# Eight of sequence 0's sixteen state units move from the last stage of a three-block kernel into its front

**Trace summary.** How to read it: one execution, slowest core, us unless ns; L and a number is a source line. 1 busy time by engine, 2 the same in 40 slices (tenths; PEclk the granted TensorE clock), 3 DMA queues, 4 the chain that set the end, 5 groups by cost and what they waited for, 6 DMA issues and landing times.

```text
span 395.3 us, 3904 instructions
## 1 busy us (share of the span) xinstructions
PE 341.9 (86%) x1172; PEld 174.4 (44%) x1180; DVE 333.0 (84%) x506; ACT 222.6 (56%) x347; POOL 251.1 (64%) x181
## 2 busy tenths in 40 slices
PE   0899999999999997799987857688879878789997
PEld 0443667777667432233332432233435334325366
DVE  6797897584577972889999999989999999999672
ACT  2589888854324988257543444558535576344511
POOL 4543472341224002389999988999979999799510
PEclk9999999999999997589999999999989999999999
DMA  8200000000000006033324331333433344413001
GB/s 264 106 0 1 2 0 2 2 2 0 0 2 1 0 16 171 21 112 106 96 65 132 108 111 52 103 106 113 117 91 81 90 126 129 108 53 106 0 2 53
DMA packets 17574, 26.17 MB, mean 66 GB/s; under 512 B 1801, under 2 KB 6418, under 8 KB 17554
## 3 DMA queue, kind: packets, MB, share of 16 engines
q1 hardware_dynamic: 16210, 24.79, 21.5%
q10 hardware_dynamic: 1344, 1.14, 0.9%
HBM read 24.61 MB, written 1.31 MB: 66 GB/s over the span
## 4 chain that ended last, share of the span: by engine, by line
PE 43%; DVE 23%; POOL 13%; issue 12%; ACT 7%; DMA 1%; POOLq 0%; DVEq 0%; SPq 0%; ACTq 0%
DVE SCR L1196 13%; PE PS L315 8%; PE PS L322 8%; POOL SCR L1387 5%; DVE SCR L1184 5%; ACT PS L874 4%; POOL XI L1387 3%; POOL SCR L1402 3%; PE PS L406 3%; PE PS L411 3%; PE PS L554 2%; PE PS L523 2%; PE PS L369 2%; PE PS L370 2%; PE PS L309 2%
## 5 line engine op out<-in xcount | busy, mean ns | idle before, releaser
L1196 DVE TENSOR_TENSOR_SCAN SCR<-PS,SCR 128x1024 f32<-128x1024 f32 x64 | 144.7, 2276 | 1.2 <-POOL SCR L1402 1.2
L874 ACT ACTIVATE PS<-DT,nega 128x511 f32<-128x511 f32 x128 | 83.0, 681 | 87.2 <-DVE SCR L1196 86.8
L1387 POOL TENSOR_TENSOR SCR<-SCR,PP 128x1024 f32<-128x1024 f32 x43 | 101.1, 2359 | 14.3 <-DVE SCR L1196 14.3
L554 PE MATMUL PS<-SCR,eye 128*128 128x512 f32 x176 | 86.5, 616 | 9.2 <-POOL SCR L1387 7.6
L1184 DVE TENSOR_TENSOR SCR<-DU,PS 128x1024 f32<-128x1024 f32 x48 | 57.5, 1198 | 6.0 <-PE PS L523 6.0
L1402 POOL TENSOR_TENSOR SCR<-DU,XI 128x512 f32<-128x512 f32 x32 | 40.7, 1273 | 27.3 <-DMA XI<-bc_rows 27.3
L554 PEld LDWEIGHTS PS<-SCR,eye 128*128 128x128 f32 x176 | 33.0, 196 | 45.1 <-issue 30.4
L1387 POOL TENSOR_TENSOR XI<-SCR,PP 128x1024 f32<-128x1024 f32 x20 | 47.3, 2368 | 3.5 <-DVE SCR L1196 3.5
L554 PE MATMUL PS<-XI,eye 128*128 128x512 f32 x80 | 38.0, 598 | 1.6 <-POOL XI L1387 1.2
L1311 POOL TENSOR_SCALAR rstd<-moments 128x4 f32<-128x4 f32 x19 | 4.4, 233 | 43.7 <-DVE moments L977 43.0
L1317 POOL TENSOR_TENSOR rstd<-rstd,power 128x4 f32<-128x4 f32 (+1 forms) x19 | 24.9, 1311 | 1.6
(11 more groups left out here) (175 smaller groups left out, 581.2 us busy)
## 6 DMA issues: line engine op xcount, KB each, us to landing
PP<-bc_rows SPq DMA_DIRECT2D x64, 256.0 KB, 3.2
XI<-bc_rows SPq DMA_DIRECT2D x16, 256.0 KB, 3.3
out_dram<-X SPq DMA_DIRECT2D x3, 256.0 KB, 3.7
ffn_int<-in_ffn_dram ACTq DMA_DIRECT2D x1, 576.0 KB, 7.4
X<-in_x_dram SPq DMA_DIRECT2D x2, 256.0 KB, 3.7
X<-in_x_dram ACTq DMA_DIRECT2D x2, 256.0 KB, 5.2
sel<-in_sel_dram SPq DMA_DIRECT2D x1, 512.0 KB
att<-in_att_dram SPq DMA_DIRECT2D x1, 256.0 KB, 6.8
```

The lines of the kernel that those rows point to most:

```text
L554: last = mm(bank_y[:, h, :], ident, term_ring[n % TERMS][:, h, :], start=False, stop=(n % NS == NS - 1), skip_group_check=True)
L874: last = activation(decay_ring[n % 2][:, h, 1:T], DT[g][:, h, 1:T], ACT.Exp, scale=nega[:, NS * h + s:NS * h + s + 1])
L1196: ve.tensor_tensor_scan(flat(state_ring[r]), flat(decay_ring[r % 2]), flat(drive_ring[r]), 0.0, ALU.mult, ALU.add).then_inc(scanned, 1)
L1387: gp.tensor_tensor(term_ring[n % TERMS], state_ring[r], c_ring[r].unsqueeze(1).to_broadcast([P, DH, T]), ALU.mult).then_inc(weighed, 1)
```

**Timings so far.**

| | before |
|---|---|
| median of 3 runs | 397.02 us |
| profiled execution | 397.05 us, span 395.3 us |
| busy TensorE / VectorE / ScalarE / GpSimd | 341.9 / 333.0 / 222.6 / 251.1 us |
| scans of the stage (L1196) | 64, 2.276 us each |
| GpSimd's products with C (L1387) | 43 + 20, 2.36 us each |
| front: first drive input made by VectorE | 149.71 us |
| stage: first drive starts | 156.59 us |

**Computes.**

```python
xz = xn @ in_proj_w                       # 128 -> 2 x 256
xi, z = jnp.split(xz, 2, axis=-1)
xc = silu(conv4(xi) + conv_b)             # causal, 4 taps, per channel
dbc = xc @ x_proj_w                       # dt (8), B (16), C (16)
dt = softplus(dbc[..., :8] @ dt_proj_w + dt_proj_b)
A = -jnp.exp(A_log)                       # 256 channels x 16 states
# for t in sequence:
h = exp(dt_t[..., None] * A) * h + (dt_t * u_t)[..., None] * b_t[:, None, :]
y = einsum('bds,bs->bd', h, c_t)          # sum over the 16 states
# then
y = (y + xc * D_skip) * silu(z)
x = x + y @ out_proj_w
```

**Modification.** Units 0 to 7 of sequence 0 are worked in the front, with buffers that are free there. GpSimd makes all eight drives and the products with C; units 0 to 5 are written to six places of their own, 6 and 7 are added by GpSimd to the places of 0 and 1. The six sums and the opening of the y bank (skip weights times xc of sequence 0) stand in TensorE's front list. Decays use the PSUM pair of sequence 0. So that sequence 0 gets there early, all engines' front lists are put in another order, and its FFN and Mamba projections come ahead of the other sequences'. The convolution now reads its taps from PSUM rather than from a copy, and the gate's projection comes before the input's. The stage works units 8 to 63; its first decays wait each for their own PSUM pair, the first drive for the third dt, and VectorE does the first scan between the first and second drive.

```diff
+EARLY = 8
+ACCS = 6
+        early_drive, early_state = [tiles(0, 0), tiles(0, 2)], [tiles(0, 4), tiles(0, 6)]
+        early_decay_pair, early_sum = PS[0], [DU[q][:] for q in range(1, B)] + [XI[q][:, :, 0:T] for q in range(1, B)]
...
+            for n in range(EARLY):                     (queue of DMAs)
+                load_row(n, 0, n)
+                load_c(n)
...
+            def begin_early(_):                        (TensorE)
+                pe.wait_ge(skip_set, 1)
+                pe.wait_ge(scanned, EARLY)
+                for h in range(DH):
+                    mm(PS[0][:, h, :], skip[h], XC[0][:, h, :], start=True, stop=False, skip_group_check=True)
+            def early_total(k):
+                if k + ACCS < EARLY:
+                    pe.wait_ge(added_early, k + 1)
+                else:
+                    pe.wait_ge(weighed, k + 1)
+                for h in range(DH):
+                    last = mm(PS[0][:, h, :], ident, early_sum[k][:, h, :], start=False, stop=False, skip_group_check=True)
+                last.then_inc(y_summed, 1)
...
+                    (first_down, 2), (gates, 1), (first_down, 3), (inputs, 1), (turn4, 2), (gates, 2), (turn4, 3),
+                    (inputs, 2), (gates, 3), (x_projection, 1), (inputs, 3), (dt_late_half, 1), (x_projection, 2),
+                    (dt_first_half, 1), (dt_late_half, 2), (dt_first_half, 2), (begin_early, 0), (early_total, 2),
+                    (early_total, 3), (early_total, 4), (early_total, 5), (x_projection, 3), (early_total, 0),
+                    (dt_late_half, 3), (dt_first_half, 3), (early_total, 1)):
                 step(unit)
...
+            def early_decay(n):                        (ScalarE)
+                act.wait_ge(zeros_early, 1)
+                if n >= 1:
+                    act.wait_ge(scanned, n)
+                for h in range(DH):
+                    last = activation(early_decay_pair[:, h, 1:T], DT[0][:, h, 1:T], ACT.Exp, ...)
+                last.then_inc(decayed, 1)
...
             def begin_conv(q):
                 act.wait_ge(xi_out, q + 1)
-                activation(XI[q][:, :, 3:T + 3], PS[q][:], ACT.Copy)
...
+            def early_scan(n):                         (VectorE)
+                dve.wait_ge(driven_apart, n + 1)
+                dve.wait_ge(decayed, n + 1)
+                if 2 <= n < 2 + ACCS:
+                    dve.wait_ge(weighed, n - 1)
+                ve.tensor_tensor_scan(flat(early_state[n % 2]), flat(early_decay_pair), flat(early_drive[n % 2]), 0.0,
+                                      ALU.mult, ALU.add).then_inc(scanned, 1)
...
+                    (third_stats, 3), (hidden2, 1), (normalise3, 3), (first_drive_input, 0), (add_first_ffn, 1),
+                    (fourth_stats, 1), (early_scan, 0), (hidden0, 2), (normalise4, 1), (hidden1, 2), (hidden0, 3),
+                    (early_scan, 1), (hidden1, 3), (hidden2, 2), (early_scan, 2), (hidden2, 3), (add_first_ffn, 2),
+                    (fourth_stats, 2), (early_scan, 3), (add_first_ffn, 3), (fourth_stats, 3), (normalise4, 2),
+                    (early_scan, 4), (normalise4, 3), (convolve, 1), (early_scan, 5), (convolve, 2), (early_scan, 6),
+                    (early_scan, 7), (convolve, 3)):
...
+            clear(0)
             dve.wait_ge(du_first, 1)
-            for n in range(NS * B):
+            drive(EARLY)
+            clear(1)
+            for n in range(EARLY, NS * B):
...
-                if n % RING != APART:
+                if n % RING != APART and n > EARLY + 2:
                     drive(n)
-                if n >= 1:
+                if n > EARLY:
                     scan(n - 1)
+                if EARLY < n <= EARLY + 2:
+                    drive(n)
...
+            def early_drive_product(n):                (GpSimd)
+                pool.wait_ge(du_first, 1)
+                pool.wait_ge(b_loaded[n % 2], 16 * (n // 2 + 1))
+                if n >= 2:
+                    pool.wait_ge(scanned, n - 1)
+                gp.tensor_tensor(early_drive[n % 2], DU[0][:], b_ring[n % 2].unsqueeze(1).to_broadcast([P, DH, T]),
+                                 ALU.mult).then_inc(driven_apart, 1)
+            def early_weigh(n):
+                pool.wait_ge(scanned, n + 1)
+                pool.wait_ge(c_loaded[n % RING], 16 * (n // RING + 1))
+                dst = early_sum[n] if n < ACCS else early_state[n % 2]
+                gp.tensor_tensor(dst, early_state[n % 2], c_ring[n % RING].unsqueeze(1).to_broadcast([P, DH, T]),
+                                 ALU.mult).then_inc(weighed, 1)
+            def early_add(n):
+                gp.tensor_tensor(early_sum[n % ACCS], early_sum[n % ACCS], early_state[n % 2], ALU.add).then_inc(added_early, 1)
...
+                    (early_drive_product, 0), (root4, 1), (early_drive_product, 1), (after_normalise4, 1),
+                    (early_weigh, 0), (early_drive_product, 2), (early_weigh, 1), (early_drive_product, 3),
+                    (early_weigh, 2), (root4, 2), (early_drive_product, 4), (root4, 3), (early_weigh, 3),
+                    (after_normalise4, 3), (early_drive_product, 5), (early_weigh, 4), (early_drive_product, 6),
+                    (early_weigh, 5), (early_drive_product, 7), (early_weigh, 6), (early_add, 6), (early_weigh, 7),
+                    (early_add, 7)):
```

More of the change, by code:

```diff
@@ L42 @@
 TERMS = 6
+EARLY = 8
+ACCS = 6
 SMALL = 5
-SPLIT_FROM = 4
+SPLIT_FROM = 8
 EPS = 1e-5
@@ L54, with drive_number, row_number, summed @@
 NVEC = ALOG + DH * NS
+def drive_number(n):
+    return APART * ((n - EARLY) // RING) + n % RING
+def row_number(i):
+    return EARLY + i - EARLY // RING
+def summed(n):
+    return n - EARLY + 1 + ACCS
 def last_ffn(q, j, m=0):
@@ L220, in build @@
         dt_made, du_first, du_made = (sem(n) for n in ("dt_made", "du_first", "du_made"))
-        zeros_set, b_spread, decayed, driven, driven_apart, scanned, weighed, y_summed = (
-            sem(n) for n in ("zeros_set", "b_spread", "decayed", "driven", "driven_apart", "scanned", "weighed",
+        zeros_early, added_early, zeros_set, b_spread, decayed, driven, driven_apart, scanned, weighed, y_summed = (
+            sem(n) for n in ("zeros_early", "added_early", "zeros_set", "b_spread", "decayed", "driven", "driven_apart", "scanned", "weighed",
                              "y_summed"))
@@ L263, in _, with store_rows @@
             sp.dma_start(sel[:], sel_in[:, 0:NS, :]).then_inc(loaded_s, 16)
-            for q in QS:
+            def store_rows(q):
                 sp.wait_ge(rows_taken, q + 1)
@@ L276, in load_b, with load_row, load_c @@
                     sp.wait_ge(bc_stored[g], 16)
[L277 to L282, removed]
-            for n in range(NS * B):
+                load_row(row_number(i), g, s)
+            def load_row(k, g, s):
+                if k >= 2:
+                    sp.wait_ge(driven_apart, k - 1)
+                sp.dma_start(b_ring[k % 2], bc_rows[g][s:s + 1, :].to_broadcast([P, T])).then_inc(b_loaded[k % 2], 16)
+            def load_c(n):
                 g, s = divmod(n, NS)
@@ L287, in _ @@
                 sp.dma_start(c_ring[n % RING], bc_rows[g][NS + s:NS + s + 1, :].to_broadcast([P, T])).then_inc(c_loaded[n % RING], 16)
+            store_rows(0)
+            sp.wait_ge(conv_done, 1)
+            sp.wait_ge(bc_stored[0], 16)
+            sp.wait_ge(out_diff, B)
+            sp.wait_ge(kept_diff, B)
+            sp.wait_ge(added_diff, B)
+            for n in range(EARLY):
+                load_row(n, 0, n)
+                load_c(n)
+            for q in QS[1:]:
+                store_rows(q)
+            load_b(EARLY // RING)
+            for n in range(EARLY, NS * B):
+                load_c(n)
                 if n % RING == 0 and n + RING < NS * B:
@@ L416, in first_down, with gates, inputs @@
                      [tile(q, 4 + j) for j in range(HJ)]).then_inc(down_first, 1)
-            def inputs(q):
+            def gates(q):
                 pe.wait_ge(loaded_s, 16 * SMALL)
                 pe.wait_ge(xn_made, q + 1)
+                mm(PA[q], inp[:, 2 * P:3 * P], tile(q, 2), start=True, stop=True)
+                mm(PB[q], inp[:, 3 * P:4 * P], tile(q, 2), start=True, stop=True).then_inc(z_out, 1)
+            def inputs(q):
+                pe.wait_ge(z_silu, q + 1)
                 mm(PA[q], inp[:, 0:P], tile(q, 2), start=True, stop=True)
                 mm(PB[q], inp[:, P:2 * P], tile(q, 2), start=True, stop=True).then_inc(xi_out, 1)
[L424 to L427, removed]
             def x_projection(q):
-                pe.wait_ge(z_silu, q + 1)
                 pe.wait_ge(xc_made, q + 1)
@@ new lines, in _ @@
+                    (receptance_product, 0), (value_product, 2), (added, 2), (key_product, 3), (numerator, 0),
+                    (receptance_product, 1), (value_product, 3), (receptance_product, 2), (att_output, 0), (added, 3),
```

(124 more changed lines are left out.)

110 lines of the change are left out of this document (36 added, 74 removed).

**Outcome.** The edit cost 1.4% of the run time.

The changed kernel takes 402.98 us, median of 4 runs (400.22 to 406.08), against 396.92 us for the kernel before (396.71 to 398.82): ratio 1.0139, 95% interval 1.0105 to 1.0173. The four went with TensorE's mean granted clock: 400.22 us at 0.961, 402.77 at 0.953, 403.19 at 0.949 and 406.08 at 0.945. In two of the kernels further down one execution each fell into a slower state (401.97 and 397.53 us) and is left out of the median.

The account below looks back on a forecast made before the run. TensorE was taken to limit the front, VectorE and GpSimd to be nearly full in the stage. Stage -25.6 us, later first scan +6.5 (sum -19), new stalls +6: 397 - 19 + 6 = 384 us, 8 in 10 between 375 and 396.

Parts of the forecast that it names:

- faster: Whole kernel: a time below the 397 us before, chance 0.82; within 0.5% had 0.06, slower 0.12.
- The prediction's own sum: Whole kernel: 25.6 us less in the stage, first scan 6.5 later, 6 of new stalls: 397 - 19 + 6 = 384.
- Taking eight units out shortens the stage by 25.6 us: Stage: 205.2 us for 64 units is 3.2 us a unit, so eight units fewer save 25.6 us.
- TensorE's list is full and ends 12 us later, for six totals and the opening: Front: seven pieces at 1.72 us add 12.0 us, moving the list's end from 153.35 to near 165.4 us.
- 6 us of new stalls: Front: in-order VectorE scans wait for 2.36 us GpSimd products, with normalisations for TensorE behind them; 6 us taken.
- The early units' own cost in the front: Front: 12.0 us more TensorE; 18.2 us of scans fit VectorE's free time, GpSimd's 42.5 us chain just fits.
- The stage opens better, its first scan 2.2 us after TensorE's list: Stage opening: no wait for a second drive, first scan near 167.6 against 161.11 us, 6.5 us later.
- Slower way named: 402 us: Front: GpSimd pairs show 3 us per early unit on TensorE's path, half clock in gaps, over 24 us; slower 0.12.

**Why the prediction was wrong.**

Predicted were 384 us (375 to 396) and "faster"; measured were 402.98 against 396.92 us. The main cause of the outcome is that the front's new order and its new pieces, without any early unit, already cost 15 to 16 us: with both in place and all 64 units in the stage, the kernel took 413.7 us against 397.2. The eight early units then earned 10.7 us of it back, too little to reach the kernel before. (The lists of that run were made for the early units, so 16 us may overstate what an order with sequence 0 ahead has to cost.)

The prediction's own sum puts it in the same place. By it the early units were to gain 25.6 us in the stage and to cost 12.0 us of TensorE and 6 us of stalls, 7.6 us net, and the stage's new opening was to gain 5.5 us more, as 12.0 us of list were to delay the first scan by 6.5 only. The early units gained 10.7 us, 3.1 more than that; order and pieces, which were to gain 5.5 us, cost 16.4. So the 19 us between forecast and result lie in order and pieces.

| step, profiled executions | first scan of the stage, us | span, us |
|---|---|---|
| before | 161.1 | 395.3 |
| + convolution from PSUM, gate first, new opening of the stage (old lists) | 165.0 (+3.9) | 402.7 (+7.4) |
| + sequence 0 ahead in all lists | 172.6 (+7.7) | 410.4 (+7.7) |
| + eight early units = the change | 185.4 (+12.8) | 398.4 (-12.0) |

- *Taking eight units out shortens the stage by 25.6 us.* Right: from the first scan to the last one of the chain it shrank from 206.5 us (new order, no early unit) to 181.7 us, 24.8 us. The working had one slip: the scan read as the last one of the stage is the third from the end (in the kernel before, three scans run back to back from 363.99 to 370.63 us), so its 64 scans took 209.5 us, not 205.2, and eight units are 26.2 us.
- *TensorE's list is full and ends 12 us later, for six totals and the opening.* This step failed, and with it the forecast. It took the list as a sum of products whose order is free, and so put the cost of the new order and of the new pieces at nothing: with the new pieces in the old order, and no early unit, the kernel took 405.0 us, 7.4 more than before, and with sequence 0 ahead as well 413.7, another 8.7. In the kernel before, four sequences went through the last steps of the front side by side, and TensorE was busy 93.05 of 94 us. With sequence 0 ahead, the last sequence's chain of dependent steps (normalise, turn, gate, Silu, input, convolution, Silu, x projection, dt) stands at the end with little else to do. The last normalisation ahead of it began at 127.6 us before, at 128.1 with the new pieces in the old lists, at 140.3 with the new order and no early unit and at 146.1 in the changed kernel. From 137 to 169 us of the kernel with the new order and no early unit, TensorE waited six times for one step of another engine, 9.5 us together, the longest 4.76 us; after that wait a pair of records took 2.08 us that had taken 1.13 before it. In the changed kernel, TensorE was busy 112 of the 123 us from 60 to 183 us.
- *6 us of new stalls, because scans in VectorE's list wait for GpSimd's products, with normalisations for TensorE behind them.* Its size stays open, as no run took GpSimd's products out of the front. Shortening all eight scans to 16 elements gave no gain (402.5 us), so their length alone doesn't cost; their waits were still there. The trace of the changed kernel shows a stall of a kind that was not named: a small operation of VectorE ahead of the last normalisation took 1.45 us instead of 0.16 and ended with a product of GpSimd (146.13 and 146.11 us), and this normalisation began at 146.1 us against 140.3 without early units.
- *The early units' own cost in the front.* Priced at 12.0 us of TensorE, it measured 12.8 us of first scan; that the two agree is luck, for it isn't made of totals alone. Totals of one column (10.3 us of TensorE gone) brought the first scan 2.9 us forward and the time 6.8 us down. ScalarE's table loads, which the prediction had not seen, cost 2.5 us of first scan and 4.6 us of time: early decays with the function of their neighbours dropped 10 loads of 1.28 us. Both cuts together brought 5.4 us of first scan and 394.0 us of time, against 397.6 for the kernel before; by time that is 9.0 us of the some 14 that the early units cost in the front (24.8 us out of the stage, 10.7 gained). The Trainium skill, ScalarE: Activation LUTs, Table sets: the hidden batching unit, advises to batch activation calls by set rather than by function; the trace agrees that alternating costs loads, with 26 after against 11 before. For most of the rest a trace alone speaks: with both cuts in place, the last two early scans and a wait of 1.50 us between them stood ahead of the last convolution, which began at 162.6 us instead of 156.9 without early units. No run moved them.
- *The stage opens better, its first scan 2.2 us after TensorE's list.* The first scan came 2.5 us after it (182.9 to 185.42). But the opening then lost more: the first eight scans took 26.1 us from first to eighth start, 22.2 before. The kernel with the old lists and no early unit lost the same there (25.8 us), so this comes with the new opening, not with the early units.
- *Slower way named: 402 us, by GpSimd's pair of products showing on TensorE's path with the clock halved in the gaps.* The time was right by luck. TensorE did fall to half clock (0.54 from 165.2 to 168.9 us), but the cause was another: without any early unit, and so without any such pair, the kernel was slower still.

**What to carry to other kernels.**

TensorE's list was full here because of its order: when work of one strand is pulled ahead in such a list, ask what is left to overlap the last strand's chain of dependent steps, and price that before the work that is moved. Take the order alone as an experiment, without the work it was made for; here it cost more than the whole change. Where several chains are nearly as long, a cut in one only shows the next: shortening the scans gained nothing, yet with the table loads and the totals cut it was the scans that stood ahead of the last convolution. An engine that has time to spare (ScalarE) can still lose it to table loads if a second function is laid between calls of a first.

**What the runs showed of the hardware.**

VectorE's smallest operations waited for GpSimd's products. The factor of a normalisation, 4 elements per partition, took 0.16 us (median) before and at most 0.17 us, but 1.19 and 1.45 us in two places of the changed kernel. The VectorE timeline of the changed kernel:

```profile
121.75 1.19 DVE L1044 TENSOR_SCALAR factor<-rstd 128x4 f32<-128x4 f32 x1
...
144.68 1.45 DVE L1044 TENSOR_SCALAR factor<-rstd 128x4 f32<-128x4 f32 x1
```

and GpSimd's, in the same execution:

```profile
120.56 2.36 POOL L1437 TENSOR_TENSOR SCR<-DU,XI 128x1024 f32<-128x1024 f32 x1
...
143.77 2.34 POOL L1447 TENSOR_TENSOR XI<-SCR,PP 128x1024 f32<-128x1024 f32 x1
```

The products end at 122.92 and 146.11 us, the two small operations at 122.94 and 146.13: each ends when the product does. With the early scans cut to 16 elements, VectorE came to the same operation earlier, 0.07 us after the start of a product, and it took 2.30 us, to the product's end at 146.57 us:

```profile
144.23 2.34 POOL L1447 TENSOR_TENSOR XI<-SCR,PP 128x1024 f32<-128x1024 f32 x1
...
144.30 2.30 DVE L1044 TENSOR_SCALAR factor<-rstd 128x4 f32<-128x4 f32 x1 [1.17 <-POOL rstd L1397]
```

The Trainium skill, SBUF — State Buffer, Who interferes with whom, states that VectorE in a 2-port mode and GpSimd exclude each other for a whole instruction; the ends agree with it, though no trace here shows in which mode the operation ran. The two waits of the changed kernel, about 1.0 and 1.3 us more than the usual 0.16, stand ahead of normalisations; its trace marks no wait of TensorE behind these two, so what they cost is not shown.

A table load of ScalarE took 1.28 us, with no gap behind it: in the changed kernel a load started at 123.19 us and the next activation at 124.48. The Trainium skill, ScalarE: Activation LUTs, What ACT_TABLE_LOAD costs, gives 1.283 us and a drain of 1.38 us on top of it; the load agrees with the trace, the drain doesn't show in it.
